# A subtraction of a recurrence moved from VectorE to GpSimd

### What does this kernel compute?

```python
f0 = sigmoid(x @ wf0 + bf0 + h_up @ uf0)
f1 = sigmoid(x @ wf1 + bf1 + h_left @ uf1)
hsum = h_up + h_left
i = sigmoid(x @ wi + bi + hsum @ ui)
o = sigmoid(x @ wo + bo + hsum @ uo)
g = tanh(x @ wc + bc + hsum @ uc)
c = f0 * c_up + f1 * c_left + i * g
h = o * tanh(c)
out = x_residual + h
```

### What was edited?

For all steps above 20 cells GpSimd computes the low half of x, under a semaphore of its own, and VectorE does it for the rest. TensorE and the loads into x's buffers wait for the semaphore of the engine that does it. GpSimd's program becomes a loop over the steps: the subtraction of step k, then the clearing of the block whose first step is k + 3, then the additions to DRAM that are due, five steps after the last step of their rows. The clearing also waits until the second step after the buffer's last use is done.

```diff
+        x_lo_by_pool = sem("x_lo_by_pool")
...
+        def by_pool(k):
+            return diagonal(steps[k][0])[1] > MERGED
+
+        def pool_through(k):
+            return sum(by_pool(q) for q in range(k + 1))
...
                 if blk > X2_SLOTS:
-                    sp.wait_ge(x_lo_ready, last_of_block(blk - X2_SLOTS) + 1)
+                    used = last_of_block(blk - X2_SLOTS)
+                    sp.wait_ge(x_lo_ready, used + 1 - pool_through(used))
+                    if pool_through(used):
+                        sp.wait_ge(x_lo_by_pool, pool_through(used))
...
                 if blk >= H_SLOTS:
                     pool.wait_ge(h_added[s], 16 * (blk // H_SLOTS))
+                    pool.wait_ge(h_done, h_at(last_of_block(blk - H_SLOTS) + 2))
...
-            for blk in range(len(blocks)):
-                if blk >= HW // ROWS:
-                    clear_left(blk)
-                for a, z in pieces(blk):
-                    add_rows(blk, a, z)
+            def x_low(k):
+                pool.wait_ge(x_hi_ready, k + 1)
+                pool.tensor_tensor(x_half(k, 1), x_row(k), x_half(k, 0), ALU.subtract).then_inc(x_lo_by_pool, 1)
+
+            first_step_of = {last_step_of[d0 - 1] + 1: blk for blk, (d0, _) in enumerate(blocks) if blk >= HW // ROWS}
+
+            def due(blk, z):
+                return min(len(steps) - 1, last_step_of[blocks[blk][0] + z - 1] + AHEAD + 2)
+
+            for k in range(len(steps)):
+                if by_pool(k):
+                    x_low(k)
+                if k + AHEAD in first_step_of:
+                    clear_left(first_step_of[k + AHEAD])
+                for blk in range(len(blocks)):
+                    for a, z in pieces(blk):
+                        if due(blk, z) == k:
+                            add_rows(blk, a, z)
...
-                pe.wait_ge(x_lo_ready, k + 1)
+                if by_pool(k):
+                    pe.wait_ge(x_lo_by_pool, pool_through(k))
+                else:
+                    pe.wait_ge(x_lo_ready, k + 1 - pool_through(k))
...
                 cells(k)
-                if k + AHEAD < len(steps):
+                if k + AHEAD < len(steps) and not by_pool(k + AHEAD):
                     x_low(k + AHEAD)
                 h_and_its_high(k)
```

### What did one profiled run look like?

One profiled execution on the slowest core, in us unless ns is written; L12 is line 12 of the kernel. 1 busy time (PEld: TensorE's weight loads), 2 busy tenths in 40 slices (PEclk: granted clock), 3 DMA queues, 4 the chain that ended last, 5 costly groups with the idle time before them and its releaser, 6 DMA issues.

```text
span 2007.0 us, 48523 instructions
## 1 busy us (share of the span) xinstructions
PE 1826.0 (91%) x19476; PEld 1398.0 (70%) x19476; DVE 1649.3 (82%) x4721; ACT 1289.2 (64%) x2831; POOL 299.7 (15%) x390
## 2 busy tenths in 40 slices
PE   6999999999678765899999999999999999999974
PEld 2444444444223325789999989988899899999874
DVE  4899998886787774688887899999999987888874
ACT  2767677667314424677777767766666677777763
POOL 3334344333111112000000000000000000000001
PEclk9999999999799985899999999999999999999995
DMA  7677877764889988666434333333322334434556
GB/s 308 257 282 274 312 298 288 281 246 147 301 321 397 386 312 231 125 122 110 100 75 77 80 82 85 85 82 79 70 48 64 69 67 81 87 60 80 85 92 122
DMA packets 220098, 334.57 MB, mean 167 GB/s; under 512 B 133344, under 2 KB 171616, under 8 KB 215264
## 3 DMA queue, kind: packets, MB, share of 16 engines
q1 hardware_dynamic: 195008, 239.46, 35.8%
q0 software_dynamic: 17952, 66.85, 18.0%
q10 hardware_dynamic: 6912, 25.17, 3.1%
HBM read 188.68 MB, written 133.96 MB: 161 GB/s over the span
## 4 chain that ended last, share of the span: by engine, by line
PE 26%; DVE 26%; ACT 5%; issue 2%; DMA 2%; SPq 1%; POOL 0%; DVEq 0%; ACTq 0%; POOLq 0%
PE gates_ps L1143 18%; DVE ring L1273 5%; ACT tanh_c L1250 4%; DVE cell L1291 4%; DVE h_rows L1310 3%; PE gates_ps L1168 3%; DVE h_split L1322 3%; DVE kept_sum L1278 3%; DVE new L1284 3%; PE gates_ps L1151 2%; PE gates_ps L1164 2%; DVE hsum L1337 2%; DVE h_split L1313 2%; DMA out<-skewed_last 1%; DVE h_split L1301 1%
## 5 line engine op out<-in xcount | busy, mean ns | idle before, releaser
L1143 PE MATMUL gates_ps<-x_split,gate_w_split 128*128 128x76 f16 (+62 forms) x7050 | 519.1, 225 | 6.9 <-issue 3.6
L1143 PEld LDWEIGHTS gates_ps<-x_split,gate_w_split 128*128 128x128 f16 x7050 | 453.1, 99 | 13.3 <-issue 4.0
L1143 PE MATMUL gates_ps<-h_split,gate_w_split 128*128 128x56 f16 (+57 forms) x6804 | 398.7, 211 | 53.1 <-DVE h_split L1301 39.6
L1143 PEld LDWEIGHTS gates_ps<-h_split,gate_w_split 128*128 128x128 f16 x6804 | 342.1, 99 | 70.6 <-DVE h_split L1301 53.9
L323 PE MATMUL conv_ps<-x_in,ring 128*128 128x512 f32 x768 | 343.4, 600 | 6.6 <-POOL x_in L302 6.1
L1232 ACT ACTIVATE ring<-gates_ps,ps_scale 128x12 f32<-128x12 f32 (+58 forms) x470 | 282.3, 601 | 90.6 <-PE gates_ps L1143 63.4
L1250 ACT ACTIVATE tanh_c<-cell 128x4 f32<-128x4 f32 (+58 forms) x470 | 150.8, 321 | 279.9 <-DVE cell L1291 278.8
L1273 DVE TENSOR_TENSOR ring<-ring,cell 128x8 f32<-128x8 f32 (+58 forms) x470 | 210.3, 447 | 80.7 <-ACT ring L1232 77.1
L323 PEld LDWEIGHTS conv_ps<-x_in,ring 128*128 128x128 f32 x768 | 142.0, 190 | 172.8 <-issue 163.2
L359 ACT ACTIVATE gate<-conv_ps 64x1024 f32<-64x1024 f32 x128 | 130.4, 1019 | 169.4 <-PE conv_ps L323 168.3
L1119 POOL DMA_DIRECT2D out<-h_rows x34 | 41.3, 1215 | 1183.8 <-DVE h_rows L1310 883.8
(11 more groups left out here) (138 smaller groups left out, 2517.3 us busy)
## 6 DMA issues: line engine op xcount, KB each, us to landing
out<-h_rows POOLq DMA_DIRECT2D x31, 2048.0 KB, 14.1
x_in<-x_tiles SPq DMA_DIRECT2D x24, 2312.0 KB, 9.1
conv_scratch<-soft SPq DMA_DIRECT2D x32, 1024.0 KB, 5.2
x_slot<-x_res SPq DMA_DIRECT2D x48, 512.0 KB, 8.1
ring<-conv_scratch SPq DMA_DIRECT2D x48, 512.0 KB, 6.8
x_slot<-x_tiles SPq DMA_DIRECT2D x8, 2312.0 KB, 8.8
ring<-toeplitz SPq DMA_DIRECT2D x32, 512.0 KB, 3.8
out<-skewed ACTq DMA_DIRECT2D x32, 512.0 KB, 7.1
```

Source lines behind the costliest of these rows:

```text
L1143: return pe.matmul(gate_ps[g], w_split[:, w_half, part, GATES.index(g), :], rhs, start=start, stop=stop, skip_group_check=True)
```

### How long did it take before?

| what | value |
|---|---|
| time, median of 3 runs | 2010.64 us (2010.43 to 2012.55) |
| the profiled execution | 2008.8 us |
| its span | 2007.0 us |
| PE / DVE / ACT / POOL busy over the span | 91% / 82% / 64% / 15% |
| 950 to 1050 us: PE, DVE, ACT, POOL busy | 100.00, 81.85, 77.59, 2.39 us |
| 1350 to 1450 us, about the widest diagonal | 100.00, 93.10, 67.06, 3.37 us |
| 1750 to 1850 us | 100.00, 85.24, 76.73, 3.92 us |
| VectorE's subtractions (L1257) | 470, median about 0.3 us, from 758.2 to 1991.6 us |
| waits of the core's engines in stage 3 for the subtraction | PEld 0.9 us, PE 0.8 us |

### What was predicted before the run?

In the widest steps VectorE (93% busy) and TensorE (100%) both looked like bounds. Nothing for the removal, 430 x 0.07 = 30 us of overhang, less 4 us of clearing waits: +26 us, to 2036 us, range 2004 to 2085.

### Faster or slower?

Change in run time: +3.0%.

The kernel got slower: 2069.84 us (median of 4 runs, 2068.63 to 2075.05) against 2010.66 us, a ratio of 1.0301 with a 95% interval of 1.0282 to 1.032. The profiled execution took 2075.05 us, its span 2073.3 us.

A forecast was written before the change was run, and what follows sets the result against it.

The forecast's parts named there:

- Taking the subtraction off VectorE is worth nothing: VectorE between cell and tanh's product: removing 430 subtractions should mostly lengthen the wait for tanh; counted as nothing.
- A GpSimd pass of 246 elements takes 0.43 to 0.66 us: GpSimd's added subtraction: estimated 0.43 to 0.66 us for 246 elements with two inputs, from passes in the profile before.
- Each engine holds the other up: VectorE and GpSimd, both on operands in SBUF, were expected to delay each other; slower had a chance of 0.60.
- No row of before shows it: The skill's whole-instruction exclusion between two-input VectorE operations and GpSimd reads of SBUF was said to appear nowhere before.
- The pass overhangs the free place between cell and tanh by 0.07 us a step, over 430 steps: GpSimd's pass outlasts VectorE's free time, roughly 0.35 us plus the old wait: 430 x 0.07 = 30 us added.
- The clearing's waits give 4 us back: Earlier clearing on GpSimd can take away the waits of 4.3 us for it; counted as 4 us less.

### Why was the prediction right in direction and wrong in size?

The change cost 59.2 us. The forecast was 26 us more than before, to 2036 us, less than half of that; the measured 2069.84 us lies within the range given, 2004 to 2085.

The main cause: while GpSimd's subtraction reads SBUF, VectorE's operations with two inputs in SBUF wait. In 140 of the 142 widest steps (those whose next diagonal has more than 92 cells) the pass of up to 0.7 us falls on the product that makes the cell's new part, and lengthens it, from 0.41 to 0.86 us at 242 columns, 57.0 us in all. With memsets of about the same duration in the pass's place, which only write, the kernel took 2009.91 us (2012.88 us for the kernel before beside it), and with the subtraction done on both engines 2070.57 us.

- **"Taking the subtraction off VectorE is worth nothing."** Right within a few us. It stood between the cell and the product behind tanh, in tanh's shadow (0.41 us against a wait of 0.47 us). VectorE's waits for tanh grew by 96 us in all (41.1 + 46.7 to 103.4 + 80.3), with the subtraction on VectorE as well as on GpSimd the time was the same within 2 us (one run), and with the subtraction gone and memsets on GpSimd it was 3 us below the kernel before. That VectorE was 93% busy said nothing on this instruction.
- **"A GpSimd pass of 246 elements takes 0.43 to 0.66 us."** A little short: it is recorded with 0.71 us, and with 0.65 us where it starts beside an idle VectorE. There its two inputs cost 1.9 ns a column (0.65 us at 246 columns, 0.35 us at 84). The Trainium skill, GPSIMD Engine Reference, section 3.1 (Elementwise — side-by-side cycle accounting), gives some 2.6 cycles an element for two inputs, which makes an estimate of 2.2 ns at 1.2 GHz; the trace lies a little below it.
- **"Each engine holds the other up."** Right that VectorE is held. What was shown: a two-input pass and a one-input pass on GpSimd hold VectorE's two-input operations, and memsets don't; the held operation ends after the pass, in the median 0.24 us for the new part, about the time that its columns take, and 0.13 us for the cells. The Trainium skill, SBUF — State Buffer, section "Who interferes with whom", says that a VectorE instruction with two SBUF inputs contends with a GpSimd instruction that reads SBUF and "not with one that only writes it"; the runs with the memsets (2009.91 us) and with the one-input pass (2033.33 us) agree.
- **"No row of before shows it."** This was overlooked: the trace of the kernel before has it, in the first stage. There 16 of the 48 multiply-and-add operations of L467 (the first layer's corners), with two inputs in SBUF, meet a GpSimd pass of 1.31 us with one input, and are recorded with 1.47 us in place of 0.42; each ends 0.21 us after the pass. Operations with one input in SBUF are not held by the same passes: the statistics of L393 took 0.67 to 0.69 us in all of 120 cases beside one, and the products of L428, which read their other input from PSUM, 1.22 to 1.23 us in all of 31. So that it takes two inputs in SBUF is shown too, and the size of a hold could have been read before the change. The timeline of the kernel before:

```profile
66.61 1.31 POOL L302 TENSOR_SCALAR x_in<-x_in,shift_scale 128x1152 f32<-128x1152 f32 x1
66.66 1.47 DVE L467 SCALAR_TENSOR_TENSOR corner_conv<-skewed_last,kernels,corner_conv 128x196 f32<-128x196 f32 x1
```

  The lengths of the other two over the whole run, in ns (least, median, most):

```profile
L393 DVE BATCH_NORM_STATS2 bn<-x_in x96: 666/669/694, 16.3 to 467.5; 128x6 f32<-128x512 f32 x96
L428 DVE TENSOR_TENSOR prod<-conv_ps,gate x128: 1206/1222/1229, 29.0 to 502.9; 64x1024 f32<-64x1024 f32 x128
```

- **"The pass overhangs the free place between cell and tanh by 0.07 us a step, over 430 steps."** This is the step that failed, twice; the 0.07 us was an estimate of the overlap that no row gave. First, the place: GpSimd doesn't choose the moment when VectorE is free, it starts when its input is there. In a wide step the high half is ready while VectorE sums the halves of h, so the pass meets the product for the new part; in a narrower one it meets the sum that makes the cells. It reached the wait for tanh, 0.47 us long in a wide step, in only 3 of 430 cases, and that place stayed empty. The hold is 0.40 us a wide step (57.0 us over 142). Started after the cells, where the forecast had put it, the pass cost 0.15 us a wide step in the product behind tanh, and the kernel took 2036.91 us, 24 us more than the kernel before beside it. That this is close to the 26 us forecast is in part luck: it is made of 142 steps at 0.15 us and some smaller holds, not of 430 at 0.07, and it belongs to a place where the changed kernel's pass was not. Second, the count: a mean over all 430 steps mixes steps in which VectorE's chain decides with steps in which TensorE's does. With GpSimd's subtraction kept out of the widest steps the cells were still held 34 us in all in the 288 others, and the kernel took 2014.21 us against 2014.45 before.
- **"The clearing's waits give 4 us back."** The waits went; with the new order alone the ratio was 0.9991 (0.9981 to 1.0), so 0 to 4 us.

Why the widest steps: there VectorE makes both halves of h and their sum (`hsum`), and TensorE's matmuls on this sum already followed it closely (its weight loads waited 37.7 us before the change). The hold at the start of the chain from the new part to `hsum` was passed on: TensorE's matmuls waited 54.7 us more for it. In 100 us of narrower steps, from 950 us and again from 1750 us on (diagonals of some 47 to 82 cells), TensorE was busy for all 100.00 us both before and after, and VectorE for 82 and 85 us before and 79 and 78 us after.

What stays open: in the steps with up to 72 cells the sum grew by 3.7 us with the change and 5.2 us with the subtraction on both engines, which may be a small part of the holds there or spread between executions. Whether GpSimd's pass in its turn waits for a VectorE operation that began first wasn't isolated; begun during the sum of the halves of h it is recorded with 0.71 us, and with 0.65 us beside an idle VectorE.

### What carries over to other kernels?

Before work is moved to an idle engine, ask at which moment its inputs come and what the engine that it can hold up does at that moment; look in the trace at hand for a place where the two already meet, and read the size of a hold there; price the hold on the one instruction that it will meet, times the steps in which its chain decides. A removal is worth what the next instruction gains, not its own length: look whether the one behind it waits for something else anyway. If GpSimd has to read SBUF beside a VectorE that sets the pace, tie its start to a place where VectorE waits (here that brought the ratio from 1.0301 to 1.0114), or give it only the steps in which another engine is the limit (1.0005). Neither was faster than leaving the subtraction on VectorE.

### What did the runs show of the hardware?

- VectorE's operations with two inputs in SBUF were held by GpSimd passes with one or two inputs in SBUF (0.42 to 1.47 us beside a pass of 1.31 us, 0.41 to 0.86 us beside one of 0.7 us); those with one input in SBUF weren't held by such passes, and those with two weren't held by memsets.
- A GpSimd memset of 736 columns is recorded with 1.32 us before and 0.74 us after. Before, it started 0.64 us into the recorded issue of a DMA on the same engine (1.21 us long); after, it stood alone. A recorded length on GpSimd can hold the rest of what came ahead of it.
- GpSimd's issue of a DMA, and its memset, seem to hold one operation of VectorE, which has one input. With the pass after the cells, the rounding of h, a one-input operation of 0.29 us, took 0.53 to 0.63 us 12 times, each time 0.28 to 0.36 us behind the start of such an issue (9) or of a clearing by memset (3), as in these lines of its timeline:

```profile
1347.66 1.22 POOL L1132 DMA_DIRECT2D out<-h_rows  x1
1348.02 0.56 DVE L1344 TENSOR_SCALAR h_split<-h_rows 128x242 f16<-128x242 f32 x1
```

  No run tested this; by the sums it is 3.6 us in that kernel, and none in the kernel before, where none of its 142 roundings was held (39.5 us in all, a mean of 278 ns): 6 of them ran beside an issue there, but had started 0.26 us ahead of it. Beside a clearing memset one rounding took 0.45 us with all subtractions on VectorE, and two took 0.45 and 0.92 us with GpSimd's subtraction kept out of the widest steps.
